# Two 64-row score tiles against zero-padded keys, with the query eviction on ScalarE

## The chip, the cores and the metric
The program runs on one core of a Trainium2 chip. The metric is the device time of one execution in microseconds, the median of three executions. Engines are written as in the profile: PE is TensorE (PEld its weight loads), DVE VectorE, ACT ScalarE, POOL GpSimd, SP SyncE (it issues DMAs).

## The reference
Eight residual blocks run one after the other on x of shape 16 x 256 x 128, each behind a layer norm. The change is in the first, an attention with 16 heads of 64:

```
normed = x * jax.lax.rsqrt(jnp.mean(x * x, axis=-1, keepdims=True) + EPS)
qkv = normed @ W_qkv.T + b_qkv
scores = jnp.einsum('bqhd,bkhd->bhqk', q, k)
scores = jnp.where(causal_mask, -jnp.inf, scores)
attn = jax.nn.softmax(scores, axis=-2)      # over the queries
z = jnp.einsum('bhqk,bkhd->bqhd', attn, v)
return z @ W_o.T + b_o
```

The other seven blocks (two gated MLPs, two attentions with heads of 8, a Fourier attention, a routed attention with four experts, an MLP with sign weights) are the same in both kernels.

## The kernel before
The function `attention64` is one stage of the program; no work of the stages before or after overlaps it. It handles 128 jobs: 16 batches times 8 pairs of heads. A pair has 2 x 64 = 128 features, so q, k and v of a pair are projected together with full 128 x 128 weights. Everything but the mask is f32; an f32 matmul appears in the trace as two passes, so one call of `pe.matmul` gives two MATMUL rows, and a bf16 one gives one.

A score tile of one head is 128 keys (partitions) by 384 columns of a PSUM bank: columns 0 to 255 are keys 0 to 127 against all 256 queries, columns 256 to 383 are keys 128 to 255 against queries 128 to 255 (the causal half of the other key tile). There are four such banks, two heads times two jobs in turn (`psS`).

The order on each engine is written out by hand. `pipeline` runs `step(s)` for consecutive steps, and `s.has(k)` asks whether the job k places ahead of the step's own exists. In the step of job j the engines do:

- PE: the scores of j (L818 the mask, added as a matmul of a bf16 identity with a bf16 mask tile over both diagonal squares; L822 and L826 the products of keys and queries for the two heads), the projections of j+1 (L836 q, L837 k, L841 v), the output projection of j-2 (L864), probabilities times values of j-1 (L850 and L853).
- DVE: minus the row maximum of head 0 of j (L916, L917), the evictions of q, k and v of j+1 from PSUM with their biases (L941, L942, L946, in `take_kv`), the maximum of head 1, the reciprocal of the sums (L927), and after the last pair of a batch the addition to x and its statistics.
- ACT: the exponentials of both heads of j (L893, L895), then the copy of the output of j-1 out of PSUM (L901).
- POOL: values times reciprocal sums of j-1 (L800); before the first pair of each batch it first copies the batch's tokens (L795), for which it waits until the last v projection of the batch before is done.

In the scores each head has its own 64 of the 128 partitions of `kT` and `qT`, and `tile_position=(64 * h, 0)` puts the two heads on the two 64-row halves of the PE array. The output side uses two 64-column halves in the same way (L850, L853). All the rest uses the whole array.

The waits that matter: scores of j wait for `q_ready`, `k_ready` (DVE) and, for the bank, `exp_done` of job j-2. The projections of j+1 wait until q and k of j have left PSUM. ACT waits for `negmax_ready`, DVE's reciprocal for `exp_done`, POOL for `rsum_ready`, L850 for `vr_ready`.

Of the kernel before, what the change touches and what calls it, by code (L numbers as in the profile page):

```python
# [11 lines left out]
ALU = mybir.AluOpType  # L12
ACT = mybir.ActivationFunctionType
AX_X = mybir.AxisListType.X

P = 128
D = 128
BATCHES = 16
SEQ = 256
# [732 lines left out]
def attention64(nc, m, w):  # L752
# [7 lines left out]
    with ExitStack() as ctx:  # L760
        sem, sb, begin = stage(nc, ctx, "a64")
        xcur = sb("xcur", [P, SEQ])
        qT = sb("qT", [P, 2, SEQ])
        kT = sb("kT", [P, 2, SEQ])
        v = sb("v", [P, 2, 4, L0_HD])
        vr = sb("vr", [P, 2, 4, L0_HD])
        probs = sb("probs", [P, 2, 2, 384])
# [4 lines left out]
        pb = lambda n: ctx.enter_context(nc.psum_tensor(f"a64_{n}", [P, 512], F32))  # L772
        psQ, psV, psZ, psX = pb("psQ"), pb("psV"), pb("psZ"), pb("psX")
        psS = [[pb(f"psS{a}{h}") for h in range(2)] for a in range(2)]
        tokens_ready = sem("tokens_ready")
        qk_projected, q_ready, k_ready = sem("qk_projected"), sem("q_ready"), sem("k_ready")
        v_projected, v_ready, scores_ready, negmax_ready = sem("v_projected"), sem("v_ready"), sem("scores_ready"), sem("negmax_ready")
        exp_done, rsum_ready, vr_ready = sem("exp_done"), sem("rsum_ready"), sem("vr_ready")
# [4 lines left out]
        @block.sync  # L783
        def _(sp):
            for dst, src in m.later_loads:
                sp.dma_start(dst, src).then_inc(m.rest_loaded, 16)

        @block.gpsimd
        def _(pool):
            def step(s):  # L790

                if s.has(2) and (s.at + 2) % L0_PAIRS == 0:
                    if s.known(2, 1):
                        wait_alone(pool, v_projected, s.n(2), pool_passed)
                    pool.tensor_copy(xcur[:, :], m.xT16[:, s.batch(2), :]).then_inc(tokens_ready, 1)  # L795
                if s.has(-1):
                    wait_alone(pool, rsum_ready, s.n(-1, 1, 1), pool_passed)
                    if s.known(-1, 2):
                        wait_alone(pool, pv_ready, s.n(-1, 1, -1), pool_passed)
                    pool.tensor_tensor(vr[:, s.parity(-1), :, :], v[:, s.parity(-1), :, :],  # L800
                                       rsum[:, s.parity(-1), :].unsqueeze(2).to_broadcast([P, 4, L0_HD]), ALU.mult).then_inc(vr_ready, 1)

            pipeline(pool, plan, step)

        @block.tensor
        def _(pe):
            pe.wait_ge(m.l0_loaded, m.l0_loads)

            def scores(s):

                a = s.parity(0)
                pe.wait_ge(q_ready, s.n(0, 1, 1))
                pe.wait_ge(k_ready, s.n(0, 1, 1))
                if s.known(0, 2):
                    pe.wait_ge(exp_done, s.n(0, 2, -2))
                for h in range(2):
                    diagonal = psS[a][h][:, :].rearrange("p (t c) -> p t c", t=2)[:, :, 0:P]
                    pe.matmul(diagonal, m.identity_bf[:, :], m.causal[:, :].unsqueeze(1).to_broadcast([P, 2, P]),  # L818
                              start=True, stop=False, skip_group_check=True)
                for h in range(2):  # L820
                    r = slice(64 * h, 64 * h + 64)
                    pe.matmul(psS[a][h][:, 0:SEQ], kT[r, a, 0:P], qT[r, a, :], start=False, stop=False,  # L822
                              tile_position=(64 * h, 0), skip_group_check=True)
                for h in range(2):
                    r = slice(64 * h, 64 * h + 64)
                    pe.matmul(psS[a][h][:, SEQ:384], kT[r, a, P:SEQ], qT[r, a, P:SEQ], start=False, stop=True,  # L826
                              tile_position=(64 * h, 0), skip_group_check=True).then_inc(scores_ready, 1)

            def project(s):
                p = s.expert(1)  # L830
# [40 lines left out]

            def step(s):
                if s.has(0):
                    scores(s)
                if s.has(1):
                    project(s)
                if s.has(-2):
                    project_out(s)
                if s.has(-1):
                    prob_values(s)  # L880

            pipeline(pe, plan, step)

        @block.scalar
        def _(act):
            def step(s):
                if s.has(0):
                    a = s.parity(0)
                    for h in range(2):
                        act.wait_ge(negmax_ready, s.n(0, 2, h + 1))  # L890
                        if h == 0 and s.known(0, 2):
                            act.wait_ge(pv_ready, s.n(0, 1, -1))
                        act.activation(probs[:, a, h, 0:SEQ], psS[a][h][:, 0:SEQ], ACT.Exp, bias=negmax[:, a, 2 * h:2 * h + 1],  # L893
                                       accum_out=sums[:, a, 2 * h:2 * h + 1])
                        act.activation(probs[:, a, h, SEQ:384], psS[a][h][:, SEQ:384], ACT.Exp, bias=negmax[:, a, 2 * h + 1:2 * h + 2],  # L895
                                       accum_out=sums[:, a, 2 * h + 1:2 * h + 2]).then_inc(exp_done, 1)
                if s.has(-1):
                    act.wait_ge(pv_ready, s.n(-1, 1, 1))
                    if s.known(-1, 2):
                        act.wait_ge(out_step, s.n(-1, 1, -1))  # L900
                    act.activation(zT[:, s.parity(-1), :], psZ[:, 0:SEQ], ACT.Copy).then_inc(zT_ready, 1)  # L901

            pipeline(act, plan, step)

        @block.vector
        def _(dve):
            dve.wait_ge(m.l0_loaded, m.l0_loads)

            def step(s):
# [25 lines left out]
            def take_kv(s):  # L935

                c, p = s.parity(1), s.expert(1)
                dve.wait_ge(qk_projected, s.n(1, 1, 1))
                if s.known(1, 2):
                    dve.wait_ge(scores_ready, s.n(1, 2, -2))  # L940
                dve.tensor_scalar(qT[:, c, :], psQ[:, 0:SEQ], w.bqk[:, p, 0:1], None, ALU.add).then_inc(q_ready, 1)  # L941
                dve.tensor_scalar(kT[:, c, :], psQ[:, SEQ:512], w.bqk[:, p, 1:2], None, ALU.add).then_inc(k_ready, 1)  # L942
                dve.wait_ge(v_projected, s.n(1, 1, 1))
                if s.known(1, 2):
                    dve.wait_ge(vr_ready, s.n(1, 1, -1))
                dve.tensor_tensor(v[:, c, :, :].rearrange("p (h t) d -> p t h d", h=2),  # L946
                                  psV[:, 0:SEQ].rearrange("p (t h d) -> p t h d", t=2, h=2),
                                  w.bv[:, p * P:(p + 1) * P].rearrange("p (h d) -> p h d", h=2).unsqueeze(1).to_broadcast([P, 2, 2, L0_HD]),
                                  ALU.add).then_inc(v_ready, 1)
# [733 lines left out]
```

## Time and profile before

| what | value |
|---|---|
| median of 3 runs | 2944.47 us (2944.34 to 2947.51) |
| the profiled execution | 2944.34 us, its span in the trace 2942.6 us |
| PE busy | 2582.3 us (88%), 21177 matmul rows |
| DVE busy | 1958.5 us (67%) |
| ACT busy | 1577.3 us (54%) |
| POOL busy | 490.1 us (17%) |
| mean granted TensorE clock | 0.934 |

`attention64` runs from about 41.5 us to 572 us of the span. The timeline gives a start and a duration for each merged group of instructions. A PE row's duration ends about 0.17 us after its stream of columns has passed, so consecutive PE rows overlap; what a group occupies the array for is the distance from its start to the start of the next group. "issue" as a releaser means that the profile shows nothing that the engine waited for.

### The profile page before, as it was taken

Reading aid. Unit: us, or ns where it says so; the run is one execution under the profiler, and the core shown is the slowest. Engines: PE = TensorE matmul, PEld = TensorE weight load, DVE = VectorE, ACT = ScalarE, POOL = GpSimd, SP = SyncE. Lnnn points to the kernel's source line nnn. Section 1 sums busy time; section 2 is a strip of 40 time slices with the busy share of each in tenths; the row PEclk is TensorE's granted clock in tenths of the full one; section 3 lists DMA queues with packets and bytes.
Section 4 is the critical chain, followed back from the end, with each engine's and each line's share of the span. In section 5 each row is a group of like instructions: output and inputs, shape, how many; then the busy total and the mean of one; then the engine's idle time right before and its main releaser. Section 6 shows DMA issues by size and latency. Waiting matters only on the chain. (4 is left out here: it accounts for less than half of the span.)

```text
span 2942.6 us, 71873 instructions
## 1 busy us (share of the span) xinstructions
PE 2582.3 (88%) x21177; PEld 1696.7 (58%) x21177; DVE 1958.5 (67%) x4869; ACT 1577.3 (54%) x3823; POOL 490.1 (17%) x1071
## 2 busy tenths in 40 slices
PE   5999999796999776649999999999999977999798
PEld 3777777553666444426666666666666644666454
DVE  6666666645878457737787777877778755888211
ACT  2555555423777422226777776777777753666310
POOL 2111111101221000002221222222222203332000
PEclk9999999996999887758999999999999987999899
DMA  4000000001322000002222222222222202222001
GB/s 128 1 0 0 0 0 0 1 1 44 77 70 72 1 1 0 0 17 76 73 72 71 71 75 69 71 73 71 72 71 71 75 25 62 70 66 66 1 0 29
DMA packets 123330, 128.37 MB, mean 44 GB/s; under 512 B 17402, under 2 KB 102222, under 8 KB 123215
## 3 DMA queue, kind: packets, MB, share of 16 engines
q1 hardware_dynamic: 123214, 126.94, 16.0%
q8 instruction: 60, 0.98, 0.1%
q14 instruction: 56, 0.45, 0.1%
HBM read 85.36 MB, written 39.88 MB: 43 GB/s over the span
## 5 line engine op out<-in xcount | busy, mean ns | idle before, releaser
L631 DVE TENSOR_REDUCE a_rowmax<-a_psS 128x2 f32<-128x512 f32 x1536 | 996.0, 685 | 303.9 <-PE a_psS L443 284.1
L561 ACT ACTIVATE a_probs<-a_psT 128x512 f32<-128x512 f32 x1536 | 882.4, 595 | 332.5 <-PE a_psT L455 305.2
L443 PE MATMUL a_psS<-stackk,stackq 65*128 65x256 bf16 x3072 | 607.8, 280 | 103.8 <-DMA stackk<-mask_dram 54.9
L455 PE MATMUL a_psT<-stackq,stackk 98*128 98x256 bf16 x3072 | 593.6, 275 | 14.3 <-ACT a_probs L561 4.7
L443 PEld LDWEIGHTS a_psS<-stackk,stackq 65*128 65x128 bf16 x3072 | 237.2, 98 | 335.0 <-DVE a_rowmax L631 180.2
L469 PE MATMUL a_psO<-a_probs,values 128*32 128x256 f32 x6144 | 414.5, 388 | 0.0
L455 PEld LDWEIGHTS a_psT<-stackq,stackk 98*128 98x128 bf16 x3072 | 275.9, 98 | 115.1 <-ACT a_probs L561 54.0
L893 ACT ACTIVATE a_probs<-a_psS,a_negmax 128x256 f32<-128x256 f32 x256 | 121.2, 473 | 257.0 <-DVE a_negmax L917 257.0
L469 PEld LDWEIGHTS a_psO<-a_probs,values 128*32 128x32 f32 x6144 | 161.0, 109 | 148.3 <-issue 72.1
L730 POOL TENSOR_SCALAR a_negmax<-a_rowmax 128x16 bf16<-128x16 f32 x192 | 48.5, 252 | 984.5 <-DVE a_rowmax L631 982.7
L569 ACT ACTIVATE a_oT<-a_psO 128x256 f32<-128x256 f32 x384 | 145.6, 379 | 46.2 <-PE a_psO L469 46.2
L220 PE MATMUL n_turned<-identity,n_xn 128*128 128x128 f32 x256 | 70.0, 433 | 101.3 <-DVE n_xn L195 98.7
L478 PE MATMUL a_shared<-identity,a_oT 128*128 128x128 f32 x768 | 147.5, 273 | 4.4 <-ACT a_oT L569 4.4
L800 POOL TENSOR_TENSOR a_vr<-a_v,a_rsum 128x256 f32<-128x256 f32 x128 | 78.4, 612 | 372.3 <-DVE a_rsum L927 372.3
L575 ACT ACTIVATE a_negmaxT<-a_shared 16x256 bf16<-16x256 bf16 x192 | 71.5, 372 | 104.5 <-PE a_shared L485 99.0
L1098 DVE TENSOR_SCALAR mlp_h<-mlp_b,s 128x512 f32<-128x512 f32 x32 | 24.0, 751 | 140.3 <-PE mlp_b L1067 86.0
L220 PEld LDWEIGHTS n_turned<-identity,n_xn 128*128 128x128 f32 x256 | 45.7, 217 | 123.7 <-DVE n_xn L195 87.7
L1067 PE MATMUL mlp_b<-mlp_h,k 128*128 128x512 f32 x256 | 114.6, 592 | 0.0
L722 POOL TENSOR_TENSOR a_parts<-a_rest,a_parts 128x512 bf16<-128x512 f32 x96 | 111.0, 1156 | 17.8 <-POOL a_parts L720 17.8
L916 DVE TENSOR_REDUCE a_negmax<-a_psS 128x1 f32<-128x256 f32 x256 | 107.5, 420 | 5.7 <-issue 3.9
L927 DVE RECIPROCAL a_rsum<-a_sums 128x4 f32<-128x4 f32 x128 | 22.8, 178 | 127.0 <-ACT a_probs L895 127.0
L478 PEld LDWEIGHTS a_shared<-identity,a_oT 128*128 128x128 f32 x768 | 94.9, 140 | 13.0 <-ACT a_oT L569 7.2
(192 smaller groups left out, 4140.4 us busy)
## 6 DMA issues: line engine op xcount, KB each, us to landing
a_scratch<-a_parts SPq DMA_DIRECT2D x96, 384.0 KB, 2.8
stackq<-a_scratch SPq DMA_DIRECT2D x192, 96.0 KB
stackk<-a_scratch SPq DMA_DIRECT2D x192, 96.0 KB
stackq<-a_scratch SPq DMA_DIRECT2D x192, 64.0 KB
stackk<-a_scratch SPq DMA_DIRECT2D x192, 64.0 KB
stackq<-a_scratch SPq DMA_DIRECT2D x192, 32.0 KB
stackk<-a_scratch SPq DMA_DIRECT2D x192, 32.0 KB
stackq<-a_negmaxT SPq DMA_DIRECT2D x384, 4.0 KB
```

Of the source, the lines that this page charges most:

```text
L220: t = pe.transpose(turned[b][:, k * D:(k + 1) * D], xn[:, b, k, :], m.identity[:, :])
L443: mm = pe.matmul(psS[h % 2][:, t * SEQ:(t + 1) * SEQ], stackq[0:MASK_ROW + 1, b, h, t * P:(t + 1) * P], stackk[0:MASK_ROW + 1, b, h, :], s ...
L455: mm = pe.matmul(psT[h % 2][:, t * SEQ:(t + 1) * SEQ], stackk[0:MAX_ROW + 2, b, h, t * P:(t + 1) * P], stackq[0:MAX_ROW + 2, b, h, :], sta ...
L469: mm = pe.matmul(psO[g % 2][SLOT * j:SLOT * (j + 1), 0:SEQ], values[:, s.parity(off), t, 4 * g + j, :], probs[:, g % 2, j, t * SEQ:(t + 1) ...
L478: mm = pe.transpose(ps[:, t * P:(t + 1) * P], oT[:, g % 2, t * P:(t + 1) * P], m.identity[:, :])
L561: act.activation(probs[:, h // 4 % 2, h % 4, :], psT[h % 2][:, :], ACT.Exp, scale=w.exp_scale).then_inc(exp_done, 1)
L569: act.activation(oT[:, g % 2, :], psO[g % 2][:, 0:SEQ], ACT.Copy).then_inc(oT_ready, 1)
L631: dve.tensor_reduce(rowmax[:, s.parity(1), h, :], psS[h % 2][:, :].rearrange("p (t k) -> p t k", t=2), AX_X, ALU.max).then_inc(max_done, 1)
L722: pool.tensor_tensor(parts[:, :, 2, :], rest[:, :, :], parts[:, :, 1, :], ALU.subtract).then_inc(parts_ready, 1)
L893: act.activation(probs[:, a, h, 0:SEQ], psS[a][h][:, 0:SEQ], ACT.Exp, bias=negmax[:, a, 2 * h:2 * h + 1], accum_out=sums[:, a, 2 * h:2 * h ...
L916: dve.tensor_reduce(negmax[:, a, 2 * h:2 * h + 1], psS[a][h][:, 0:SEQ], AX_X, ALU.max, negate=True)
L1067: mm = pe.matmul(banks1[c % 2][:, :], w.k1[:, k, c * P:(c + 1) * P], h0[:, s.parity(0), k, :], start=(k == 0), stop=(k == CH - 1))
```

## The change
`kT` gets twice the space: for each parity and each head a full 128-partition tile, which POOL zeroes once at the start (`preset`). The keys of head 0 are written to partitions 0 to 63 of its own tile, those of head 1 to partitions 64 to 127 of its own, so that the other 64 partitions stay zero. The score matmuls then use all 128 rows with the unsplit `qT`: one head at a time, no `tile_position`. The mask becomes two 128-column matmuls per head instead of one of two diagonal squares, one ahead of the products of the first key tile and one behind those of the second. The scores of head 1 move behind the projections of the next job. On the eviction side ACT takes q (at the head of its step, ahead of the exponentials) and DVE writes k in two halves of 64 partitions after it has waited for `q_ready`.

```diff
-        kT = sb("kT", [P, 2, SEQ])
+        kT = sb("kT", [P, 2, 2, SEQ])
...
+            pool.memset(kT[:, :, :, :], 0.0).then_inc(preset, 1)
...
+            pe.wait_ge(preset, 1)
             pe.wait_ge(m.l0_loaded, m.l0_loads)
 
-            def scores(s):
-
+            def scores(s, h):
                 a = s.parity(0)
-                pe.wait_ge(q_ready, s.n(0, 1, 1))
-                pe.wait_ge(k_ready, s.n(0, 1, 1))
+                if h == 0:
+                    pe.wait_ge(q_ready, s.n(0, 1, 1))
+                    pe.wait_ge(k_ready, s.n(0, 1, 1))
                 if s.known(0, 2):
-                    pe.wait_ge(exp_done, s.n(0, 2, -2))
-                for h in range(2):
-                    diagonal = psS[a][h][:, :].rearrange("p (t c) -> p t c", t=2)[:, :, 0:P]
-                    pe.matmul(diagonal, m.identity_bf[:, :], m.causal[:, :].unsqueeze(1).to_broadcast([P, 2, P]),
-                              start=True, stop=False, skip_group_check=True)
-                for h in range(2):
-                    r = slice(64 * h, 64 * h + 64)
-                    pe.matmul(psS[a][h][:, 0:SEQ], kT[r, a, 0:P], qT[r, a, :], start=False, stop=False,
-                              tile_position=(64 * h, 0), skip_group_check=True)
-                for h in range(2):
-                    r = slice(64 * h, 64 * h + 64)
-                    pe.matmul(psS[a][h][:, SEQ:384], kT[r, a, P:SEQ], qT[r, a, P:SEQ], start=False, stop=True,
-                              tile_position=(64 * h, 0), skip_group_check=True).then_inc(scores_ready, 1)
+                    pe.wait_ge(exp_done, s.n(0, 2, h - 3))
+                ps = psS[a][h]
+
+                pe.matmul(ps[:, 0:P], m.identity_bf[:, :], m.causal[:, :], start=True, stop=False, skip_group_check=True)
+                pe.matmul(ps[:, 0:SEQ], kT[:, a, h, 0:P], qT[:, a, :], start=False, stop=True, skip_group_check=True)
+                pe.matmul(ps[:, SEQ:384], kT[:, a, h, P:SEQ], qT[:, a, P:SEQ], start=True, stop=False, skip_group_check=True)
+                pe.matmul(ps[:, SEQ:384], m.identity_bf[:, :], m.causal[:, :], start=False, stop=True, skip_group_check=True).then_inc(scores_ready, 1)
...
             def step(s):
                 if s.has(0):
-                    scores(s)
+                    scores(s, 0)
                 if s.has(1):
                     project(s)
+                if s.has(0):
+                    scores(s, 1)
                 if s.has(-2):
                     project_out(s)
...
         def _(act):
-            def step(s):
+            act.wait_ge(m.l0_loaded, m.l0_loads)
+
+            def step(s):
+                if s.has(1):
+                    act.wait_ge(qk_projected, s.n(1, 1, 1))
+                    if s.known(1, 2):
+                        act.wait_ge(scores_ready, s.n(1, 2, -2))
+                    p = s.expert(1)
+                    act.activation(qT[:, s.parity(1), :], psQ[:, 0:SEQ], ACT.Identity, bias=w.bqk[:, p, 0:1]).then_inc(q_ready, 1)
...
                 c, p = s.parity(1), s.expert(1)
-                dve.wait_ge(qk_projected, s.n(1, 1, 1))
-                if s.known(1, 2):
-                    dve.wait_ge(scores_ready, s.n(1, 2, -2))
-                dve.tensor_scalar(qT[:, c, :], psQ[:, 0:SEQ], w.bqk[:, p, 0:1], None, ALU.add).then_inc(q_ready, 1)
-                dve.tensor_scalar(kT[:, c, :], psQ[:, SEQ:512], w.bqk[:, p, 1:2], None, ALU.add).then_inc(k_ready, 1)
+                dve.wait_ge(q_ready, s.n(1, 1, 1))
+                for h in range(2):
+                    r = slice(64 * h, 64 * h + 64)
+                    k = dve.tensor_scalar(kT[r, c, h, :], psQ[r, SEQ:512], w.bqk[r, p, 1:2], None, ALU.add)
+                k.then_inc(k_ready, 1)
```

The steady step on PE in program order, before: masks of both heads, products of both heads, projections, output projection, probabilities times values.

```order
L818 MATMUL a_psS<-causal,identity_bf 128x2x128 x2
L822 MATMUL a_psS<-a_qT,a_kT 128x256 x2
L826 MATMUL a_psS<-a_qT,a_kT 128x128 x2
L836 MATMUL a_psQ<-a_xcur,l_wq 128x256
L837 MATMUL a_psQ<-a_xcur,l_wk 128x256
L841 MATMUL a_psV<-l_wv,a_xcur 128x128 x2
L864 MATMUL a_psX<-l_wo,a_zT 128x128 x2
L850 MATMUL a_psZ<-a_probs,a_vr 64x128 x2
L853 MATMUL a_psZ<-a_probs,a_vr 64x256 x2
```

The same step of the changed kernel, whose lines are numbered anew (L821 to L824 scores, L833, L834 and L838 the projections of q, k and v, L861 the output projection, L847 and L850 probabilities times values):

```order
L821 MATMUL a_psS<-causal,identity_bf 128x128
L822 MATMUL a_psS<-a_qT,a_kT 128x256
L823 MATMUL a_psS<-a_qT,a_kT 128x128
L824 MATMUL a_psS<-causal,identity_bf 128x128
L833 MATMUL a_psQ<-a_xcur,l_wq 128x256
L834 MATMUL a_psQ<-a_xcur,l_wk 128x256
L838 MATMUL a_psV<-l_wv,a_xcur 128x128 x2
L821 MATMUL a_psS<-causal,identity_bf 128x128
L822 MATMUL a_psS<-a_qT,a_kT 128x256
L823 MATMUL a_psS<-a_qT,a_kT 128x128
L824 MATMUL a_psS<-causal,identity_bf 128x128
```

The second set of scores now stands between the v projection and the output projection (L861), which follows with L847 and L850 as before.

On DVE a steady step before reads as follows: maximum of head 0, evictions of q, k and v, maximum of head 1, reciprocal.

```order
L916 TENSOR_REDUCE a_negmax<-a_psS 128x1
L917 TENSOR_REDUCE a_negmax<-a_psS 128x1
L941 TENSOR_SCALAR a_qT<-a_psQ,l_bqk 128x256
L942 TENSOR_SCALAR a_kT<-a_psQ,l_bqk 128x256
L946 TENSOR_TENSOR a_v<-a_psV,l_bv 128x2x2x64
L916 TENSOR_REDUCE a_negmax<-a_psS 128x1
L917 TENSOR_REDUCE a_negmax<-a_psS 128x1
L927 RECIPROCAL a_rsum<-a_sums 128x4
```

In the changed kernel the same place on ACT begins with the eviction of q, which DVE no longer has (L893 q, L900 and L902 the exponentials, L908 the copy of the output):

```order
L893 ACTIVATE a_qT<-a_psQ,l_bqk 128x256
L900 ACTIVATE a_probs,a_sums<-a_psS,a_negmax 128x256
L902 ACTIVATE a_probs,a_sums<-a_psS,a_negmax 128x128
L900 ACTIVATE a_probs,a_sums<-a_psS,a_negmax 128x256
L902 ACTIVATE a_probs,a_sums<-a_psS,a_negmax 128x128
L908 ACTIVATE a_zT<-a_psZ 128x256
```

## Rows read from the trace of the kernel before

**Rows 1.** The page's first line.

```profile
span 2942.6 us, 71873 instructions
```

**Rows 2.** Busy time by stretch, 200 to 300 us; columns as its heading says.

```profile
core 0: us, PE busy (x) PEld busy (x) DVE busy (x) ACT busy (x) POOL busy (x), PEclk, DMA share, GB/s
200.00:300.00 100.00, 97.49 (x745) 73.40 (x745) 63.90 (x204) 51.44 (x222) 15.76 (x27) 1.00 0.00 0
```

**Rows 3.** PE's timeline, 60 to 64.7 us: start, duration, line, operation.

```profile
60.63 0.39 PE L818 MATMUL a_psS<-causal,identity_bf 128*128 128x256 bf16 x2
60.95 0.70 PE L822 MATMUL a_psS<-a_qT,a_kT 64*128 64x256 f32 x4
61.49 0.39 PE L826 MATMUL a_psS<-a_qT,a_kT 64*128 64x128 f32 x4
61.81 0.70 PE L836 MATMUL a_psQ<-a_xcur,l_wq 128*128 128x256 f32 x2
62.34 0.59 PE L837 MATMUL a_psQ<-a_xcur,l_wk 128*128 128x256 f32 x2
62.77 0.61 PE L841 MATMUL a_psV<-l_wv,a_xcur 128*128 128x128 f32 x4
63.22 0.61 PE L864 MATMUL a_psX<-l_wo,a_zT 128*128 128x128 f32 x4
63.76 0.44 PE L850 MATMUL a_psZ<-a_probs,a_vr 128*64 128x128 f32 x4
64.03 0.60 PE L853 MATMUL a_psZ<-a_probs,a_vr 128*64 128x256 f32 x4
64.56 0.39 PE L818 MATMUL a_psS<-causal,identity_bf 128*128 128x256 bf16 x2
```

**Rows 4.** Who waited for whom, 100 to 500 us: total, times, longest.

```profile
PE a_psZ L850 <- POOL a_vr L800: 10.9, 13, 0.8
```

**Rows 5.** Timeline of the other engines, 62.9 to 66.2 us.

```profile
62.98 0.48 DVE L941 TENSOR_SCALAR a_qT<-a_psQ,l_bqk 128x256 f32<-128x256 f32 x1 [0.45 <-PE a_psQ L837]
63.38 0.47 DVE L942 TENSOR_SCALAR a_kT<-a_psQ,l_bqk 128x256 f32<-128x256 f32 x1
64.10 0.41 DVE L916 TENSOR_REDUCE a_negmax<-a_psS 128x1 f32<-128x256 f32 x1
...
64.75 0.47 ACT L893 ACTIVATE a_probs<-a_psS,a_negmax 128x256 f32<-128x256 f32 x1 [1.27 <-DVE a_negmax L917]
...
65.55 0.38 ACT L901 ACTIVATE a_zT<-a_psZ 128x256 f32<-128x256 f32 x1
65.69 0.18 DVE L927 RECIPROCAL a_rsum<-a_sums 128x4 f32<-128x4 f32 x1 [0.98 <-ACT a_probs L895]
...
66.14 0.61 POOL L800 TENSOR_TENSOR a_vr<-a_v,a_rsum 128x256 f32<-128x256 f32 x1 [3.31 <-DVE a_rsum L927]
```

**Rows 6.** Timeline of POOL and PE at a batch's end, 71 to 73.3 us.

```profile
71.08 0.61 PE L864 MATMUL a_psX<-l_wo,a_zT 128*128 128x128 f32 x4
...
71.41 0.40 POOL L795 COPY a_xcur<-xT 128x256 f32<-128x256 f32 x1 [4.66 <-PE a_psV L841]
71.77 0.61 POOL L800 TENSOR_TENSOR a_vr<-a_v,a_rsum 128x256 f32<-128x256 f32 x1
...
72.43 0.44 PE L850 MATMUL a_psZ<-a_probs,a_vr 128*64 128x128 f32 x4 [0.75 <-POOL a_vr L800]
...
73.24 0.39 PE L818 MATMUL a_psS<-causal,identity_bf 128*128 128x256 bf16 x2
```

**Rows 7.** PE's timeline in a later stage, 745.6 to 746.3 us.

```profile
745.61 0.33 PE L502 MATMUL a_shared<-l_bo_parts,ones_bf 128*128 128x128 bf16 x3
745.78 0.44 PE L503 MATMUL a_shared<-l_wo,a_yT 128*128 128x128 f32 x2
746.05 0.33 PE L502 MATMUL a_shared<-l_bo_parts,ones_bf 128*128 128x128 bf16 x3
```

**Rows 8.** Timeline of the program's start and of the stage's start.

```profile
1.08 0.20 POOL L1512 MEMSET causal<- 128x128 bf16 x1
1.23 0.31 POOL L1513 MEMSET upto<- 128x256 f32 x1
...
41.51 1.28 ACT L893 ACT_TABLE_LOAD   x1 [1.13 <-PEq L88]
41.53 0.40 POOL L795 COPY a_xcur<-xT 128x256 f32<-128x256 f32 x1 [15.64 <-POOLq L88]
...
45.27 0.59 PE L818 MATMUL a_psS<-causal,identity_bf 128*128 128x256 bf16 x2 [0.30 <-DVE a_kT L942]
```

More of the change, by code:

```diff
@@ L774, in attention64 @@
         psS = [[pb(f"psS{a}{h}") for h in range(2)] for a in range(2)]
-        tokens_ready = sem("tokens_ready")
+        preset, tokens_ready = sem("preset"), sem("tokens_ready")
         qk_projected, q_ready, k_ready = sem("qk_projected"), sem("q_ready"), sem("k_ready")
@@ L906, in _ @@
         def _(dve):
+            dve.wait_ge(preset, 1)
             dve.wait_ge(m.l0_loaded, m.l0_loads)
```

## The prediction
> **What bounds the kernel now.** I read the span first [rows 1], then the busy time by stretch inside the changed stage, then PE's timeline for one step, then the waits, then the other engines in the same step. In a steady stretch PE is busy for 97.49 of 100 us at the full granted clock (1.00, the 2.4 GHz level), DVE for 63.90, ACT for 51.44 and POOL for 15.76 [rows 2]. One step lasts from mask to mask, 60.63 to 64.56, which is 3.93 us, and no PE row in it has a wait [rows 3]. The other engines wait for PE, directly or in turn: DVE 0.45 us for the k projection, ACT 1.27 us for the maximum of head 1, DVE 0.98 us for the exponentials [rows 5]. So the stage goes at PE's pace, and one microsecond more or less of PE work in a step counts 128 times. The one place where PE waits is the end of a batch, for POOL [rows 4]: 10.9 us in 13 of them within 400 us.
>
> **What a piece of PE work costs.** I take distances between starts [rows 3]. A 256-column f32 product behind work of the same form (L837 to L841) costs 0.43 us, that is 0.215 us for each of its two passes; four passes of 128 columns (L841 to L864) cost 0.45 us, 0.11 each. L822 has four passes of 256 columns, two for each head, and costs 0.54 us rather than 0.86: the heads pass side by side on the two 64-row halves. L836 behind the 64-row products costs 0.53 us, 0.10 more than L837, which does the same work; L826 costs 0.32 us where two pairs of 128 columns side by side need 0.21. So a change of the array's division costs about 0.2 us, half as a gap before the first new row and half in that row, whose weights no longer load under earlier work. There are four of these in a step: full to 64 rows (L818 to L822), back to full (L826 to L836), to 64 columns (L864 to L850), back (L853 to L818). The last and the first cost a little less at the bf16 side.
>
> The Trainium skill, TensorEngine Tiling (Array Packing), section Tiling Modes, says that changing the tiling mode drains TensorE. By that rule, with which the gap of 0.10 us agrees, the change saves two drains per step. The same page, section Performance Considerations, names a contraction of 64 or less as the case for row tiling, and its overview promises up to twice the speed there, which speaks against giving it up. By the first alone the step would be shorter, by the second longer; the sum from the rows weighs the two.
>
> **PE after the change.** The two heads go one after the other with 128 rows, half of them zeros, and the columns decide the price, not the rows: L837 (128 rows) takes 0.43 us for the columns for which a pair of 64-row heads takes 0.43 plus its change of division. For one head: 0.43 for 256 columns, 0.22 for 128 columns, and two masks of 128 columns in bf16 at 0.055 each. The trace of before has this mixture in a later stage with the full array: three bf16 passes of 128 columns take 745.61 to 745.78, 0.17 us, and the two f32 passes behind them 0.27 us instead of 0.22 [rows 7]. So a change of type alone drains nothing; a short bf16 pass only fails to cover the next f32 weight load, and that costs 0.05 us. The other way, f32 to bf16, costs nothing beyond the passes. The new step is then:
>
> - scores of head 0: 0.067 (mask, first behind a change of division) + 0.27 + 0.215 + 0.22 + 0.055 = 0.83
> - projections q and k, the first behind a mask: 0.27 + 3 x 0.215 = 0.92; v: 0.44
> - scores of head 1: 0.055 + 0.27 + 0.215 + 0.22 + 0.055 = 0.82
> - output projection, behind a mask: 0.45 + 0.05, and the gap to the 64-column form 0.09 = 0.59
> - probabilities times values with the gap back, L850 to the next L818 as now: 64.56 - 63.76 = 0.80
>
> The sum is 4.40 us against 3.93, so +0.47 per step (0.64 more of columns, about 0.4 less for two changes of division, 0.2 for four uncovered weight loads). Of the 127 steps from first to last mask, two at the start follow other waits, and 125 x 0.467 = +58.3 us. Bounds: were the uncovered load free, 4 x 0.05 less, +33 us; were each of the seven new borders between mask and f32 work priced like a change of division (0.2 into f32, 0.11 into bf16), 0.9 more per step. I take rows 7, because they show the very sequence on the undivided array.
>
> **The batch's end.** Now POOL copies tokens at 71.41, starts the scaled values at 71.77, and PE idles until 72.43; L864 had started at 71.08 and costs 0.54 up to L850, which would have been at 71.62 [rows 6]. That is 0.81 us; DVE's eviction of v waits on the same product, and a little more (0.09 us) comes out behind it, 0.9 us in all at most of the 15 batch ends, 13.5 us. In the new order 0.82 us of scores stand between v projection and output projection. PE would come to the products with the values 0.82 + 0.05 us later after the v projection than now, and POOL, which waits for nothing else, is done 0.06 us before that. The wait goes: -13.5 us. If only half of it goes, that is 6.7 us less gain. That the cover is thin is why I keep that end.
>
> **The other engines.** DVE loses q (0.48, next start 0.40 later) and gets a second k instruction of the same 256 columns at half the partitions; no row shows a 64-partition eviction, so I bound it by zero and by the full 0.47 and take the full one, as it has the same columns. Its load is unchanged. ACT gets 128 x 256 out of PSUM, like L901: 0.38 us [rows 5], on an engine that is half idle. What is queued behind ACT's new wait is the exponential of head 0, and behind DVE's wait for `q_ready` k, v and the maximum of head 1. I lay the loop out from the step's start: k projected at 0.83 + 0.92 + 0.17 = 1.92, q evicted 2.35, both k halves and v started by 3.15, scores of head 1 done at 3.17, maximum 3.5 to 4.15, exponentials to 5.1, reciprocal 5.15 to 5.3; the scores of the next head 0 are done at 4.40 + 0.99 = 5.39. DVE is in time. The closed loop over DVE (k 0.8, v to maximum 0.33, maximum 0.65, exponentials 0.94 = 65.69 - 64.75, reciprocal 0.15, maximum 0.6) is 3.5 us, 0.9 below the new step: nothing is added.
>
> **Start of the stage.** The zeroing of 1024 f32 columns stands ahead of L795 on POOL and nothing covers it: by the two memsets, 0.11 us per 128 columns above 0.20, about 0.95 us (between 0.5 and 2) [rows 8]. The first scores, at 45.27 now, wait for q on ACT and then two k halves in a row instead of q and k on DVE, +0.4. ACT's table load of 1.28 us was hidden before the stage's first projections; now it stands behind the first two q and before the first exponential, and about half of it shows, while the second step is shorter by 0.5 since there its wait for k is covered by the scores of head 1. Together +1.2 us, between 0 and 3.
>
> **The sum**, against the profiled execution's own 2944.34 us (its span 2942.6, and 1.7 outside it; the median of the runs is 2944.47, 0.13 above): +58.3 - 13.5 + 1.2 = +46, so 2990 us, 1.6% more.
>
> **The rivals.**
> - A change of type drains PE like a change of division. For it: now every mask is next to one, so this stage can't tell them apart. Against it: rows 7. Then 0.9 x 125 = 114 us more: 3104 us. Chance 4%.
> - The evictions become the bound: ACT's q at the head of its queue holds the exponentials of head 0, and DVE's k waits for q. If a loop of 4.6 us resulted, +0.2 x 125: 3015 us. For it: two engines now stand in series for k. Against it: the loop sums to 3.5 us. Chance 7%.
> - The wait at the batch's end stays in full, POOL being late by the same amount: 3003 us. For it: only 0.06 us of margin on paper. Against it: 0.82 us of PE work is put in front of it. Chance 4%.
> - The other side, not slower: the zero-padded passes cost no more than the present ones, because L822's four passes in fact go one after the other and the step's length is set by changes of division. Then +0.64 falls away, the step is 3.75 us, and -0.18 x 125 - 13.5 + 1.2 = -35: 2909 us. It decides as soon as a step grows by less than 0.1 us, since 13.5 / 125 is paid back at the batch's ends. Against it: L822 with four passes takes as long as L836 with two. Chance 3%.
>
> **How the numbers follow.** My case has 82%, and within it 2983 to 2998, by the price of the short masks (0.02 either way on four borders is 10 us at the most), the batch's end and the start. Keeping 0.8 of the chance and taking in the near ends of the wait at the batch's end gives 2981 to 3001. A measurement of this kernel tells about 0.2%, 6 us. Slower by more than that holds the first three rivals and my case, 96% less a little for what I don't see: 0.95; no change 0.02, faster 0.03.
>
> **What would show it.** In the new profile the step from first mask to first mask is 4.40 us and PE has no wait in it; the row of the first product behind a mask is 0.05 us longer than a plain one; no gap of 0.1 us stands between the mask and its product; L847 has no wait for POOL at the batch's end; DVE waits over 1 us per step. PE waits on `k_ready` or `q_ready` would speak for the second rival, gaps before each mask for the first. I am wrong if the step is outside 4.33 to 4.48 us.

## The result and the profile after

The changed kernel takes 2991.89 us (median of 4 runs, 2988.32 to 3002.89) against 2944.43 us; the ratio is 1.0173, with a 95% interval of 1.0152 to 1.0193. It is slower by 47 us, where 46 had been forecast. Six more executions of the changed kernel took 2990.78 to 3000.67 us; the median of all ten is 2996.4 us, 52 above the kernel before.

The page of the changed kernel, its first lines:

```profile
span 2977.2 us, 72656 instructions
PE 2648.4 (89%) x21433; PEld 1793.4 (60%) x21433; DVE 1981.0 (67%) x4869; ACT 1625.1 (55%) x3951; POOL 491.0 (16%) x1072
```

Its span is 34.6 us longer than before [rows 1], less than the 47 us of the medians. That profiled execution was a short one, for a reason outside the changed stage (see the last section), so I compare the stage and not the span. The stage ends with the last addition to x: at 571.63 us before, at 621.43 after, +49.8 us.

PE's timeline of one step, changed kernel (start, duration, line, operation; here L821 and L824 are the masks, L822 and L823 the products, L833, L834 and L838 the projections, L861 the output projection, L847 and L850 probabilities times values):

```profile
60.26 0.23 PE L821 MATMUL a_psS<-causal,identity_bf 128*128 128x128 bf16 x1
60.33 0.65 PE L822 MATMUL a_psS<-a_qT,a_kT 128*128 128x256 f32 x2
60.81 0.38 PE L823 MATMUL a_psS<-a_qT,a_kT 128*128 128x128 f32 x2
61.03 0.22 PE L824 MATMUL a_psS<-causal,identity_bf 128*128 128x128 bf16 x1
61.09 0.65 PE L833 MATMUL a_psQ<-a_xcur,l_wq 128*128 128x256 f32 x2
61.58 0.59 PE L834 MATMUL a_psQ<-a_xcur,l_wk 128*128 128x256 f32 x2
62.01 0.61 PE L838 MATMUL a_psV<-l_wv,a_xcur 128*128 128x128 f32 x4
62.45 0.22 PE L821 MATMUL a_psS<-causal,identity_bf 128*128 128x128 bf16 x1
...
63.27 0.66 PE L861 MATMUL a_psX<-l_wo,a_zT 128*128 128x128 f32 x4
63.87 0.44 PE L847 MATMUL a_psZ<-a_probs,a_vr 128*64 128x128 f32 x4
64.14 0.60 PE L850 MATMUL a_psZ<-a_probs,a_vr 128*64 128x256 f32 x4
64.67 0.23 PE L821 MATMUL a_psS<-causal,identity_bf 128*128 128x128 bf16 x1
```

From mask to mask the step is 64.67 - 60.26 = 4.41 us, where [rows 3] have 3.93. The first product behind each mask costs 0.48 to 0.49 us to the next start instead of 0.43, with no gap ahead of it. In the steady stretch, the counterpart of [rows 2]:

```profile
200.00:300.00 100.00, 100.00 (x727) 83.36 (x726) 63.02 (x189) 55.69 (x225) 15.09 (x26) 1.00 0.00 0
```

PE has gone from 97.49 to 100.00 us busy in 100: more work, and hardly a wait left at the batch's end. Its waits for POOL have shrunk from the 10.9 us of [rows 4] to 1.7 us on the weight loads; the other rows are of the engines that wait for PE or for each other (waits of the changed kernel, 100 to 500 us; total, times, longest):

```profile
ACT a_qT L893 <- PE a_psQ L834: 65.2, 89, 1.2
DVE a_kT L949 <- ACT a_qT L893: 47.2, 78, 0.7
PEld a_psZ L847 <- POOL a_vr L802: 1.7, 11, 0.2
```

At a batch's end (timeline of the changed kernel, the counterpart of [rows 6]) the scores of head 1 cover POOL's copy and product:

```profile
75.74 0.65 PE L822 MATMUL a_psS<-a_qT,a_kT 128*128 128x256 f32 x2
76.02 0.40 POOL L797 COPY a_xcur<-xT 128x256 f32<-128x256 f32 x1 [4.88 <-PE a_psV L838]
76.37 0.61 POOL L802 TENSOR_TENSOR a_vr<-a_v,a_rsum 128x256 f32<-128x256 f32 x1
76.50 0.66 PE L861 MATMUL a_psX<-l_wo,a_zT 128*128 128x128 f32 x4
77.10 0.44 PE L847 MATMUL a_psZ<-a_probs,a_vr 128*64 128x128 f32 x4
```

POOL is done at 76.98, and PE goes from L861 to L847 in 0.60 us, the time that it takes in a plain step (63.27 to 63.87). From q projection to q projection the step at a batch's end is still 0.03 to 0.05 us longer than a plain one (4.44 to 4.46 against 4.41).

### The profile page after: what moved, and what is told of

The parts are those of the page before. It is cut to its first block and busy times, and to the rows that moved or that the text cites. A ratio compares the mean times of both kernels' runs of the same rounds, so it can differ in the third digit from the quotient of the medians.

```text
span 2977.2 us, 72656 instructions
## 1 busy us (share of the span) xinstructions
PE 2648.4 (89%) x21433; PEld 1793.4 (60%) x21433; DVE 1981.0 (67%) x4869; ACT 1625.1 (55%) x3951; POOL 491.0 (16%) x1072
## 5 line engine op out<-in xcount | busy, mean ns | idle before, releaser
L900 ACT ACTIVATE a_probs<-a_psS,a_negmax 128x256 f32<-128x256 f32 x256 | 120.4, 470 | 158.8 <-DVE a_negmax L925 158.8
L949 DVE TENSOR_SCALAR a_kT<-a_psQ,l_bqk 64x256 f32<-64x256 f32 x256 | 123.7, 483 | 78.8 <-ACT a_qT L893 76.9
L822 PE MATMUL a_psS<-a_qT,a_kT 128*128 128x256 f32 x512 | 167.1, 408 | 0.0
L893 ACT ACTIVATE a_qT<-a_psQ,l_bqk 128x256 f32<-128x256 f32 x128 | 60.6, 473 | 100.9 <-PE a_psQ L834 100.9
```

Source lines behind the costliest of these rows:

```text
L822: pe.matmul(ps[:, 0:SEQ], kT[:, a, h, 0:P], qT[:, a, :], start=False, stop=True, skip_group_check=True)
L949: k = dve.tensor_scalar(kT[r, c, h, :], psQ[r, SEQ:512], w.bqk[r, p, 1:2], None, ALU.add)
```

## The experiments

The steps below are distances between the starts of the same mask or product row in each trace; the totals are medians. The kernel before was run again beside each group: 2943.29 us (2937.21 to 2954.3, 14 runs) with the first four, 2944.93 us (19 runs) with the next four, 2936.33 us (11 runs) with the last two.

### The evictions alone

On the kernel before, only the ScalarE part of the diff and DVE's wait; k stays whole.

```diff
+                    act.activation(qT[:, s.parity(1), :], psQ[:, 0:SEQ], ACT.Identity, bias=w.bqk[:, p, 0:1]).then_inc(q_ready, 1)
...
-                dve.tensor_scalar(qT[:, c, :], psQ[:, 0:SEQ], w.bqk[:, p, 0:1], None, ALU.add).then_inc(q_ready, 1)
+                dve.wait_ge(q_ready, s.n(1, 1, 1))
                 dve.tensor_scalar(kT[:, c, :], psQ[:, SEQ:512], w.bqk[:, p, 1:2], None, ALU.add).then_inc(k_ready, 1)
```

> The kernel before with one part of the change alone: ScalarE evicts q at the head of its step and VectorE evicts k (whole, one instruction) after waiting for q_ready; the scores stay in 64-row pairs. My theory (the stage goes at TensorE's pace and the evictions have slack): the step stays 3.93 us, the total within 3 us of 2944. The rival (two engines in series for k become the bound, as in the prediction's second rival): the step grows towards 4.1 us or more with TensorE waiting for k_ready, total over 2960.

Measured: 2944.57 us, ratio 0.9995 (0.9978 to 1.0013). The steady step stays 3.93 us; the last addition to x comes at 573.95 instead of 571.63, 2.3 us that arise at the stage's start. Of them 1.4 are in the first step, where PE's rows reach full speed only at about 49.6 us instead of 46.5, and 0.7 in the second, where ScalarE's table load of 1.28 us now stands ahead of the first exponential and PE waits 0.77 us for `a_vr`. PE's timeline of this kernel in the steady stretch:

```profile
202.21 0.70 PE L822 MATMUL a_psS<-a_qT,a_kT 64*128 64x256 f32 x4
202.74 0.39 PE L826 MATMUL a_psS<-a_qT,a_kT 64*128 64x128 f32 x4
203.06 0.70 PE L836 MATMUL a_psQ<-a_xcur,l_wq 128*128 128x256 f32 x2
203.59 0.59 PE L837 MATMUL a_psQ<-a_xcur,l_wk 128*128 128x256 f32 x2
```

The distances 0.53, 0.32, 0.53 are those of [rows 3] to 0.01. The evictions cost the steady step nothing.

### The scores alone

The changed kernel with q back on DVE.

```diff
-                    act.activation(qT[:, s.parity(1), :], psQ[:, 0:SEQ], ACT.Identity, bias=w.bqk[:, p, 0:1]).then_inc(q_ready, 1)
...
-                dve.wait_ge(q_ready, s.n(1, 1, 1))
+                dve.wait_ge(qk_projected, s.n(1, 1, 1))
...
+                dve.tensor_scalar(qT[:, c, :], psQ[:, 0:SEQ], w.bqk[:, p, 0:1], None, ALU.add).then_inc(q_ready, 1)
```

> The changed kernel with q's eviction put back on VectorE, ahead of the two k halves. My theory: the TensorE program is the same, so the step stays 4.41 us and the total stays near 2992 (2988 to 2996); VectorE carries 0.40 us more per step and still waits for TensorE. The rival (the evictions cost part of the 47 us): the step moves by more than 0.03 us.

Measured: 2991.22 us, ratio 1.0168 (1.0137 to 1.0199), step 4.41 us, last addition to x at 621.51 against 621.43. With the experiment above, the growth of the step is all in PE's program.

### One mask of 256 columns

The changed kernel with one mask matmul per head ahead of both products.

```diff
-                pe.matmul(ps[:, 0:P], m.identity_bf[:, :], m.causal[:, :], start=True, stop=False, skip_group_check=True)
+                pe.matmul(diagonal, m.identity_bf[:, :], m.causal[:, :].unsqueeze(1).to_broadcast([P, 2, P]),
+                          start=True, stop=False, skip_group_check=True)
...
-                pe.matmul(ps[:, SEQ:384], m.identity_bf[:, :], m.causal[:, :], start=False, stop=True, skip_group_check=True).then_inc(scores_ready, 1)
```

> The changed kernel with the two 128-column masks of each head made one 256-column mask ahead of both products, as the kernel before has it. Columns are the same; only the borders between short bf16 and f32 work change: a 256-column mask covers the next f32 weight load. My theory: all four uncovered loads of 0.053 us go, the step is 4.41 - 0.21 = 4.20 us, the total 26 us lower, about 2966. The rival (borders of type cost nothing, the whole growth is columns and order): the step stays 4.41 us.

Measured: 2966.99 us, ratio 1.0074 (1.0051 to 1.0098). PE's timeline of this kernel (L822 the mask, L824 and L825 the products, L834 q):

```profile
200.74 0.28 PE L822 MATMUL a_psS<-causal,identity_bf 128*128 128x256 bf16 x1
200.86 0.60 PE L824 MATMUL a_psS<-a_qT,a_kT 128*128 128x256 f32 x2
201.29 0.38 PE L825 MATMUL a_psS<-a_qT,a_kT 128*128 128x128 f32 x2
201.51 0.60 PE L834 MATMUL a_psQ<-a_xcur,l_wq 128*128 128x256 f32 x2
...
204.93 0.28 PE L822 MATMUL a_psS<-causal,identity_bf 128*128 128x256 bf16 x1
```

The product behind the mask costs 0.43 us and not 0.48, and the step is 4.19 us, 0.22 less for the same columns. So four uncovered weight loads of 0.05 us stood in the changed kernel's step, as the term said. About half of the change's loss came from the way the mask was split. The steps at the batch's end are 4.33 to 4.34 us here, 0.14 over the plain one. As I read it, head 1's shorter scores (0.77 us instead of 0.82) no longer cover all of POOL's work; that was not tested by itself.

### Both heads together

The changed kernel with head 1's scores ahead of the projections.

```diff
                 if s.has(0):
                     scores(s, 0)
+                if s.has(0):
+                    scores(s, 1)
                 if s.has(1):
                     project(s)
-                if s.has(0):
-                    scores(s, 1)
```

> The changed kernel with the scores of head 1 straight behind those of head 0, ahead of the projections. Two masks then stand next to each other, so one uncovered load goes: step 4.36 us. Nothing stands between v projection and output projection any more. My theory: the wait for POOL at the batch's end comes back with 0.8 to 0.9 us at each of 15 ends (+13 us), net of 125 x -0.05 = -6 us: about 2998. The rival (the wait was hidden by the longer step as such, not by the place of the scores): no wait at the batch's end, total 2986.

Measured: 3017.01 us, ratio 1.0252 (1.0223 to 1.0281): neither 2998 nor 2986. The first steps are 4.35 to 4.36 us, as forecast, and the batch's end is 0.82 us longer than its neighbours in the first one. But from the tenth step on, where the unrolled steps end and the loop begins, the plain steps are 4.49 us. The timeline of such a step:

```profile
214.03 0.23 PE L821 MATMUL a_psS<-causal,identity_bf 128*128 128x128 bf16 x1
...
216.17 0.59 PE L834 MATMUL a_psQ<-a_xcur,l_wk 128*128 128x256 f32 x2
...
216.80 0.47 ACT L893 ACTIVATE a_qT<-a_psQ,l_bqk 128x256 f32<-128x256 f32 x1 [0.80 <-PE a_psQ L834]
...
217.31 0.98 DVE L949 TENSOR_SCALAR a_kT<-a_psQ,l_bqk 64x256 f32<-64x256 f32 x2 [0.76 <-ACT a_qT L893]
...
217.85 0.60 PE L850 MATMUL a_psZ<-a_probs,a_vr 128*64 128x256 f32 x4
...
218.53 0.23 PE L821 MATMUL a_psS<-causal,identity_bf 128*128 128x128 bf16 x1
```

PE gets from L850 to the next mask in 0.68 us instead of 0.53 (64.14 to 64.67 in the changed kernel). The cycle of waits that closes here is mask, k projection (2.73 us to its end), q on ACT and two halves of k on DVE (to 218.29, 1.53 us), and 0.24 us until PE's mask starts: 4.50 us. I read this off the times; the views put the wait down to ACT's exponentials, which had long been done. In the unrolled steps PE starts the mask 0.10 us behind the end of k instead of 0.24, and the same cycle closes in 4.36 us, which is also what PE's own rows need. The last four steps, unrolled again behind the loop, are back at 0.10 and 4.36 us. This is the prediction's second rival, and here, where the projections end later in the step, it becomes real. In the changed kernel's order the same halves of k are ready 1.0 us ahead of the mask that needs them (62.72 + 0.98 = 63.70 against 64.67). So moving head 1 behind the projections does two things: it covers the batch's end (0.8 us at 15 ends) and it keeps the series ACT to DVE off the path.

### The heads one after the other on their own 64 rows

On the kernel before, head 0's two products ahead of head 1's two.

```diff
                     pe.matmul(psS[a][h][:, 0:SEQ], kT[r, a, 0:P], qT[r, a, :], start=False, stop=False,
                               tile_position=(64 * h, 0), skip_group_check=True)
-                for h in range(2):
-                    r = slice(64 * h, 64 * h + 64)
                     pe.matmul(psS[a][h][:, SEQ:384], kT[r, a, P:SEQ], qT[r, a, P:SEQ], start=False, stop=True,
                               tile_position=(64 * h, 0), skip_group_check=True).then_inc(scores_ready, 1)
```

> The kernel before with the two score products of head 0 ahead of the two of head 1, so that passes on the two 64-row halves no longer alternate; the same instructions, divisions of the array and evictions. My theory (the 0.64 us of columns per step in the prediction is the price of the heads no longer passing side by side): PE works through the passes in order, only the last pass of head 0 and the first of head 1 overlap, and the step grows from 3.93 to 4.4 to 4.5 us, total near 3010. The rival (64-row passes cost half of 128-row ones also by themselves): the step stays near 3.93 us and the total near 2944.

Measured: 2943.28 us, ratio 0.9994 (0.9979 to 1.0009), step 3.94 us. My expectation was wrong. PE's timeline (L822 and L824 the products, L834 q):

```profile
199.63 0.71 PE L822 MATMUL a_psS<-a_qT,a_kT 64*128 64x256 f32 x4
200.16 0.40 PE L824 MATMUL a_psS<-a_qT,a_kT 64*128 64x128 f32 x4
200.49 0.70 PE L834 MATMUL a_psQ<-a_xcur,l_wq 128*128 128x256 f32 x2
```

The four passes of 256 columns still take 0.53 us together, and all four start ahead of head 0's product of 128 columns (L824), which the program lists before head 1's of 256. The two halves of the array worked at the same time though the program does not feed them in turn. So this experiment doesn't separate the two theories that it was made for, and the next one was needed.

### 64 rows, with head 1 behind the projections

The kernel before with the changed kernel's order, each head on its own 64 rows, masks and evictions as before.

```diff
+                pe.matmul(psS[a][h][:, 0:SEQ], kT[r, a, 0:P], qT[r, a, :], start=False, stop=False,
+                          tile_position=(64 * h, 0), skip_group_check=True)
...
                 if s.has(0):
-                    scores(s)
+                    scores(s, 0)
                 if s.has(1):
                     project(s)
+                if s.has(0):
+                    scores(s, 1)
```

> The kernel before with each head's scores still on its own 64 rows, but head 1's behind the projections, where the changed kernel has them, so that the halves can't overlap; evictions and masks as before. My theory: a pass costs by its columns whether it has 64 or 128 rows, so the step has the changed kernel's columns (+0.64 us) and two more changes of the array's division (+0.4): 4.98 us, above the 4.41 of the zero-padded form; the batch's end wait is covered; total about 3062. The rival (a 64-row pass alone costs half of a 128-row one): step 4.34 us, total about 2982.

Measured: 3049.91 us, ratio 1.0386 (1.0361 to 1.041). PE's timeline (L817 mask, L820 and L822 the products of one head, L832 and L833 q and k, L837 v, L849 the last product of a step):

```profile
199.97 0.60 PE L849 MATMUL a_psZ<-a_probs,a_vr 128*64 128x256 f32 x4
200.50 0.28 PE L817 MATMUL a_psS<-causal,identity_bf 128*128 128x256 bf16 x1
200.72 0.70 PE L820 MATMUL a_psS<-a_qT,a_kT 64*128 64x256 f32 x2
201.25 0.38 PE L822 MATMUL a_psS<-a_qT,a_kT 64*128 64x128 f32 x2
201.56 0.70 PE L832 MATMUL a_psQ<-a_xcur,l_wq 128*128 128x256 f32 x2
202.10 0.59 PE L833 MATMUL a_psQ<-a_xcur,l_wk 128*128 128x256 f32 x2
202.53 0.61 PE L837 MATMUL a_psV<-l_wv,a_xcur 128*128 128x128 f32 x4
202.97 0.27 PE L817 MATMUL a_psS<-causal,identity_bf 128*128 128x256 bf16 x1
...
204.94 0.60 PE L849 MATMUL a_psZ<-a_probs,a_vr 128*64 128x256 f32 x4
```

One head's two passes take 0.53 us, as long as both heads' four in [rows 3]. A 64-row pass alone is no cheaper than a 128-row one; the whole advantage of the 64-row form is that two of them go at once. The step is 4.97 us (199.97 to 204.94), 4.98 had been expected; the total is 12 us under the 3062 expected, 8 of which are the kernel before, which took 2936 and not 2944 us beside this run. Once the heads are apart, zero padding is the better form, 4.19 us with the same 256-column masks, because it does without four changes of division.

### Values first on GpSimd

On the kernel before, POOL's two pieces of a step swapped.

```diff
-                if s.has(2) and (s.at + 2) % L0_PAIRS == 0:
...
-                    pool.tensor_copy(xcur[:, :], m.xT16[:, s.batch(2), :]).then_inc(tokens_ready, 1)
                 if s.has(-1):
                     wait_alone(pool, rsum_ready, s.n(-1, 1, 1), pool_passed)
...
+                if s.has(2) and (s.at + 2) % L0_PAIRS == 0:
...
+                    pool.tensor_copy(xcur[:, :], m.xT16[:, s.batch(2), :]).then_inc(tokens_ready, 1)
```

> The kernel before with one edit on GpSimd: the scaled values of j-1 ahead of the copy of the next batch's tokens. My theory: the wait at the batch's end goes from all 15 ends (0.82 to 0.91 us each), steps of 4.84 us become 3.93, the stage is 13.5 us shorter, total about 2930. The rival (the token copy then comes late and the first projection of the batch waits for it): part of the 0.9 us comes back as a wait of TensorE for a_xcur.

Measured: 2930.87 us, ratio 0.996 (0.9941 to 0.9978), 14 us below. The steps at the batch's end are 3.93 us, PE has no wait for `a_vr` or for the tokens, and the last addition to x comes at 557.61, 14.0 us earlier. Of these about 13.5 are the batch ends; the rest is the first step, 3.35 us here and 3.90 before, because in this execution TensorE was at full speed earlier. So the wait of [rows 6] was worth what the prediction gave it, and it could be had by itself, without touching the scores.

### Masks behind the products, and both

On the kernel before, the products first (they follow the 64-column work) and the masks next to the projections.

```diff
-                    pe.matmul(diagonal, m.identity_bf[:, :], m.causal[:, :].unsqueeze(1).to_broadcast([P, 2, P]),
-                              start=True, stop=False, skip_group_check=True)
...
+                    pe.matmul(psS[a][h][:, SEQ:384], kT[r, a, P:SEQ], qT[r, a, P:SEQ], start=True, stop=False,
...
+                    pe.matmul(diagonal, m.identity_bf[:, :], m.causal[:, :].unsqueeze(1).to_broadcast([P, 2, P]),
+                              start=False, stop=True, skip_group_check=True).then_inc(scores_ready, 1)
```

> The kernel before with the masks behind the 64-row products instead of ahead of them, so that the products follow the 64-column work directly and the masks stand next to the full-array projections: three changes of the array's division per step instead of four. My theory (a change of division costs 0.2 us): the step goes from 3.93 to 3.73 us, total 25 us lower, about 2920. The rival (VectorE's loop becomes the bound below 3.9 us): the step stays above 3.85 us with TensorE waiting for k_ready or exp_done.

Measured: 2919.25 us, ratio 0.9921 (0.9899 to 0.9942), step 3.735 us. In this kernel and the next the second product of each bank has the start flag too, and they leave out a part of the computation: their output is off by 0.070 relative, as I read it because the mask then stands alone in the first diagonal square, without the first product. The instructions are otherwise those of the full computation, and the version after them, which differs from the second in this one flag, is whole.

> Both edits on the kernel before: values first on GpSimd and masks behind the products. My theory: the two gains add, step 3.73 us also at the batch's end, total 38 us below the kernel before, about 2906. The rival: at the shorter step the copy or the evictions come late and the gains add to less than 30 us.

Measured: 2905.91 us, ratio 0.9878 (0.9856 to 0.9901).

> Values first on GpSimd and masks behind the products on the kernel before, with start=True on the first product of each bank alone, since a second start in the same bank drops the first product from the accumulation with the mask. My theory: the flag costs no time, step 3.735 us throughout, total about 2906 and below both kernels. The rival: the accumulation order costs something on the first product, step over 3.76 us.

Measured: 2899.99 us (6 runs), ratio 0.9883 (0.9861 to 0.9904) against 2936.33 beside it: 36 us faster than the kernel before, and the whole computation. PE's timeline of this version (L818 and L822 the products, L826 the masks, L836 q):

```profile
200.97 0.70 PE L818 MATMUL a_psS<-a_qT,a_kT 64*128 64x256 f32 x4
201.50 0.39 PE L822 MATMUL a_psS<-a_qT,a_kT 64*128 64x128 f32 x4
201.82 0.39 PE L826 MATMUL a_psS<-causal,identity_bf 128*128 128x256 bf16 x2
202.05 0.60 PE L836 MATMUL a_psQ<-a_xcur,l_wq 128*128 128x256 f32 x2
202.49 0.59 PE L837 MATMUL a_psQ<-a_xcur,l_wk 128*128 128x256 f32 x2
```

Behind the masks q costs 0.44 us instead of 0.53, and the masks 0.23 instead of 0.32: the change of division from the mask to the 64-row products is gone, 0.19 us. The gain of both edits is 35.5 us by the last addition to x (536.11), not 38: one step per batch, the one that follows a batch's last output projection, is 3.90 to 3.96 us and not 3.735, and the cause of that stays open.

## Why the prediction was right, point by point

- **PE sets the pace.** Shown: moving the evictions alone changed nothing, and changes of PE's program alone moved the step as calculated: to 4.41 us with the scores alone, 4.19 with one mask, 4.97 with 64 rows apart, 3.735 with the masks behind. Two came out otherwise: the heads one after the other, where I had misjudged what overlaps, and the heads together, where inside the loop the waits over ACT and DVE set the pace.
- **The step of 4.40 us.** Measured 4.41. Its parts, by the distances of the timeline: scores of head 0 0.83, projections q and k 0.92, v 0.44, head 1 0.82, output projection 0.60 (0.59 forecast), values 0.80.
- **The price of the columns** (0.64 us). Shown by the 64-row heads apart: one head's passes take as long as two heads' did side by side.
- **The change of division, about 0.2 us.** Shown by the masks behind the products, which takes away one and 0.195 us per step. The Trainium skill, TensorEngine Tiling (Array Packing), section Tiling Modes, says that a change of mode drains TensorE, and the trace agrees: about 0.1 us of gap and 0.1 us of uncovered load. The same page of the Trainium skill, section Performance Considerations, recommends row tiling for a contraction of 64. That is borne out too (0.53 us for both heads' four passes, 0.53 us for one head's two), but only while both halves have work at the same time.
- **Mask and f32 work side by side: no drain, 0.05 us per uncovered load.** Shown by the single mask, -0.22 us per step for four of them. The first rival, a drain at each change of type, falls.
- **The batch's end, -13.5 us.** The steps there were 4.75 us once and 4.84 us 14 times and are now 4.41 to 4.46; together -13.1 us. Swapping POOL's pieces on the kernel before gave -13.5 us at the same place.
- **The evictions: right in the outcome, one size off.** ACT's eviction of q takes 0.47 us and not the 0.38 that I had taken from L901. The margin held it.
- **The start of the stage, +1.2 us: mis-sized.** The prediction's own terms (0.95, 0.4 and half of 1.28, less 0.5) add up to 1.5 and not to 1.2. By the last addition to x the stage ends 49.8 us later; 125 steps of 0.48 and the batch ends make 60.0 - 13.1 = 46.9, so 2.9 us arose at the start, near the upper end of 3 that I had given. Of them 1.44 are the later first mask (45.27 to 46.71 us). The zeroing took 0.95 us, as worked out; the first projection starts 0.73 us later than before (42.80 against 42.07), and q on ACT with two halves of k behind it is the other 0.71, where 0.4 had been forecast. The table load stands where the prediction put it (1.28 us from 50.81), but PE has no wait behind it, so the half that was to show did not. What I had missed is seen in PE's first step of the changed kernel:

```profile
41.36 0.95 POOL L790 MEMSET a_kT<- 128x1024 f32 x1 [15.63 <-POOLq L88]
49.22 1.06 PE L834 MATMUL a_psQ<-a_xcur,l_wk 128*128 128x256 f32 x2
53.26 0.59 PE L834 MATMUL a_psQ<-a_xcur,l_wk 128*128 128x256 f32 x2
```

The same k projection lasts 1.06 us at 49.22 and 0.59 us one step later (0.85 and 0.43 us to the next start), so at first TensorE ran at the lower of its two levels. The granted-clock column reads 1.00 here too, so the level is read off these distances; the trace's first record of the full clock is at 50.38 us, before it was at 46.52. The first step was 5.24 us (46.71 to 51.95) and not 3.4 (the 3.90 of the kernel before less the 0.5 that the prediction took off). The later rise can't be put down to the change with certainty: the 64-row kernel with the heads apart begins with the same rows as the kernel before, at the same times to 0.1 us up to its first mask, and reached full speed at about 49.8 us, the one with the values first at 45.3. What decides when the level rises was not tested.

The mechanism held, but that the total agreed to 2 us is partly luck. The stage grew by 49.8 us and not by 46: two misses (0.014 us per step, 1.7 us in all, and 1.7 us at the start) went the same way (0.4 less gained at the batch ends is the rest). They are smaller than the scatter of the runs, and the median of all ten executions is 6 us above the forecast, inside the range of 2981 to 3001.

## What to carry to other kernels

On a PE-bound stage, price a reordering by four numbers from the trace: time per pass and column count, the extra of a row behind a change of the array's division, the extra of a wide weight load behind a short row, and the cover that each piece of work gives to a wait elsewhere. Work on half the rows paid here only while the other half was busy too; where that couldn't be had, padding with zeros was better than going back and forth (4.19 against 4.97 us). Before restructuring an engine's program to hide a wait, look at the order on the engine that is waited for: here two pieces swapped on a mostly idle engine gave the whole 13.5 us.

## What the runs showed of the hardware that I had not expected

- Two 64-row halves of TensorE work at the same time even when the program lists all of one half's passes ahead of the other's (step 3.94 against 3.93 us).
- In the heads-together kernel PE started its mask 0.24 us behind the end of the second half of k, in the unrolled steps ahead of the loop and behind it 0.10 us (timeline: k until 61.18, mask at 61.28). In the loop the waits compare with register values; that this is the reason was not tested.
- TensorE reached full speed in this stage between about 45 and 51.7 us, in kernels whose rows up to there were partly the same. What decides it stays open.
- Executions of one and the same kernel spread more than the first runs let me think: the kernel before took 2934.16 to 2954.3 us over 19 runs, after 2944.34 to 2947.51 in the first four; beside the last two experiments it went down to 2929.04. The changed kernel's profiled execution was some 13 us shorter than its median although its changed stage ran as in theory. The difference stands in a later attention with heads of 8. Pages of the kernel before and of the changed kernel, the same instruction:

```profile
L443 PE MATMUL a_psS<-stackk,stackq 65*128 65x256 bf16 x3072 | 607.8, 280 | 103.8 <-DMA stackk<-mask_dram 54.9
```

```profile
L443 PE MATMUL a_psS<-stackk,stackq 65*128 65x256 bf16 x3072 | 607.4, 280 | 85.6 <-DMA stackk<-mask_dram 39.2
```

PE waited 18 us less there, 16 of them for one DMA, with busy times alike. What makes that DMA land earlier in one execution than in another stays open. For a change inside one stage, compare the stage's own length, which the traces gave to a tenth of a microsecond, and not the spans.
